# Softmax weights split in place, and the layer norm applied by ScalarE, in an attention and mixture-of-experts layer

### Which function is being tuned?

```python
def _layernorm(x, eps=1e-05):
    m = jnp.mean(x, axis=-1, keepdims=True)
    v = jnp.var(x, axis=-1, keepdims=True)
    return (x - m) / jnp.sqrt(v + eps)

# attention, on _layernorm(x)
q = (einsum('bnd,ed->bne', y, Wq) + bq)   # k and v alike, 16 heads of 64
att = softmax(einsum('bhqd,bhkd->bhqk', q, k) / 8, axis=-1)
out = einsum('bhqk,bhkd->bhqd', att, v)
x = x + einsum('bne,de->bnd', out, Wo) + bo
# experts, on _layernorm(x): 2 shared, 16 routed, the best 4 of each token gated
probs = softmax(xt @ router_w.T); topk_p, topk_i = top_k(probs, 4)
act = gelu(up_r) * gate;  x = x + shared + routed
```

### Which lines change?

The buffer of the float32 exponentials grows from four chunks to a whole pair, and the bf16 buffer of the high half is gone. The high half is now a view: the upper 16 bits of every float32, read as bf16 with a step of two elements (so it is cut off instead of rounded), by the subtraction and as TensorE's stationary operand. The layer norm's normalisation goes from VectorE to ScalarE, as `Identity` with a scale column (the power) and a bias column (minus mean times power), which VectorE makes; it stands at a later step of the pairs 2 and 10, and GpSimd's power stands two chunks later.

```diff
-ACT_AT = dict(gate_row=0, hi_k=1, w_hi=0, hi_q=6, v_hi=8, o_hi=12, rexp=1, ln_hi=0)
+ACT_AT = dict(gate_row=0, hi_k=1, w_hi=0, hi_q=6, v_hi=8, o_hi=12, rexp=1, ln=11, ln_hi=0)
...
-              gates1=3, gates2=4, gates3=10, gates4=11, x1=0, stats0=1, stats1=2, stats2=6, stats3=7, ln=9,
+              gates1=3, gates2=4, gates3=10, gates4=11, x1=0, stats0=1, stats1=2, stats2=6, stats3=7, ln=10,
...
-TAIL_ACT = dict(o_hi=0, ln_hi=6, rexp=8, gate_hi=9)
+TAIL_ACT = dict(o_hi=0, ln=5, ln_hi=6, rexp=8, gate_hi=9)
...
-        p32 = sb("p32", [P, 4, N], F32)
-        p_hi = sb("p_hi", [P, 2, NB, N], BF16)
+        p32 = sb("p32", [P, 2, NB, N], F32)
...
+        def p_hi(h, kc):
+            return p32[:, h, kc, :].bitcast(BF16).rearrange("p (n two) -> p n two", two=2)[:, :, 1]
...
-                    nc.gpsimd.tensor_tensor(p_lo[:, h, kc, :], p32[:, s % 4, :], p_hi[:, h, kc, :],
+                    nc.gpsimd.tensor_tensor(p_lo[:, h, kc, :], p32[:, h, kc, :], p_hi(h, kc),
                                             ALU.subtract).then_inc(S["plo_ok"], 1)
...
-                    if x % PAIRS == 2 and s == 2:
+                    if x % PAIRS == 2 and s == 4:
                         rstd_of(1 + x // PAIRS)
...
+            def ln_norm(n, src):
+                act.wait_ge(S["shift_ok"], n + 1)
+                if n > 0:
+                    act.wait_ge(S["xT"], n)
+                for t in range(NB):
+                    ins = act.activation(xn[:, t, :], src[:, t, :], ACT.Identity, scale=ln[:, 2, t:t + 1], bias=ln[:, 3, t:t + 1])
+                ins.then_inc(S["xn_ok"], 1)
+
             weights_hi(0)
+            ln_norm(0, y_tok[:, 0, :, :])
             weights_hi(1)
...
-                        if c >= 4:
-                            act.wait_ge(S["plo_ok"], c - 3)
-                        act.activation(p32[:, s % 4, :], ps_s[:, s % 2, :], ACT.Exp, scale=SCALE)
                         if kc == 0 and e >= 2:
                             act.wait_ge(S["pv"], e - 1)
-                        act.activation(p_hi[:, h, kc, :], ps_s[:, s % 2, :], ACT.Exp, scale=SCALE).then_inc(S["exp_ok"], 1)
+                        act.activation(p32[:, h, kc, :], ps_s[:, s % 2, :], ACT.Exp, scale=SCALE).then_inc(S["exp_ok"], 1)
...
+                    if x % PAIRS == 2 and at == place["ln"]:
+                        ln_norm(1 + x // PAIRS, y_tok[:, 1, :, :] if x == 2 else xw)
...
-            def ln_norm(n, src):
+            def ln_shift(n):
                 dve.wait_ge(S["rstd_ok"], n + 1)
-                if n > 0:
-                    dve.wait_ge(S["xT"], n)
-                for t in range(NB):
-                    ins = nc.vector.tensor_scalar(xn[:, t, :], src[:, t, :], ln[:, 0, t:t + 1], ln[:, 2, t:t + 1],
-                                                  ALU.subtract, ALU.mult)
-                ins.then_inc(S["xn_ok"], 1)
+                nc.vector.scalar_tensor_tensor(out=ln[:, 3, :], in0=ln[:, 0, :], scalar=-1.0, in1=ln[:, 2, :],
+                                               op0=ALU.mult, op1=ALU.mult).then_inc(S["shift_ok"], 1)
...
-                    ph, pl = p_hi[:, hv, kc, q], p_lo[:, hv, kc, q]
+                    ph, pl = p_hi(hv, kc)[:, q], p_lo[:, hv, kc, q]
```

More of the change, by code:

```diff
@@ L160, in preln_layer @@
         names = """ident selz gate_zero w_hi_ok w_lo_ok w_lo_pool warm_ok b_in rw_in rw_ok bv_ok b_turned b_out_ok
-            ones_ok pinit var_ok ln_chain rstd_ok xn_ok xT xT_hi_ok xT_lo_ok x1T_in
+            ones_ok pinit var_ok ln_chain rstd_ok shift_ok xn_ok xT xT_hi_ok xT_lo_ok x1T_in
             proj hi_ok lo_ok vproj vhi_ok vlo_ok smax max_ok mT mrow_ok mrow_in smax0 max0_ok mT0 mrow0_ok
@@ L420, in _ @@
                     o_hi(X - 1)
+                if k == TAIL_ACT["ln"]:
+                    ln_norm(3, ps_m[:, 1, :].rearrange("p (t d) -> p t d", d=D))
                 if k == TAIL_ACT["ln_hi"]:
@@ L447, in ln_stats @@
                 if part == 1:
+                    if n > 0:
+                        dve.wait_ge(S["xn_ok"], n)
                     nc.vector.tensor_tensor(mean, me, mo, ALU.add)
@@ L585, in _ @@
                 ln_stats(0, y_tok[:, 0, :, :], part)
-            ln_norm(0, y_tok[:, 0, :, :])
+            ln_shift(0)
             weights_lo(0)
@@ L650, in _ @@
                         if at == place["ln"]:
-                            ln_norm(n, src)
+                            ln_shift(n)
                     if x % PAIRS == 3 and at == place["ln_lo"]:
@@ L663, in _ @@
                         dve.wait_ge(S["exp_ok"], x * 8 + s + 1)
-                        nc.vector.tensor_tensor(p_lo[:, s // 4, s % 4, :], p32[:, s % 4, :], p_hi[:, s // 4, s % 4, :],
+                        nc.vector.tensor_tensor(p_lo[:, s // 4, s % 4, :], p32[:, s // 4, s % 4, :], p_hi(s // 4, s % 4),
                                                 ALU.subtract).then_inc(S["plo_dve"], 1)
@@ L707, in _ @@
                 if k == TAIL_DVE["norm"]:
-                    ln_norm(3, turned)
+                    ln_shift(3)
                 if k == TAIL_DVE["ln_lo"]:
```

### What did one profiled run look like?

One profiled execution on the slowest core, in us unless ns is written; L12 is line 12 of the kernel. 1 busy time (PEld: TensorE's weight loads), 2 busy tenths in 40 slices (PEclk: granted clock), 3 DMA queues, 4 the chain that ended last, 5 costly groups with the idle time before them and its releaser, 6 DMA issues.

```text
span 270.8 us, 6391 instructions; the slowest of 8 cores (264.8 to 270.8 us)
## 1 busy us (share of the span) xinstructions
PE 238.7 (88%) x2414; PEld 123.2 (45%) x2414; DVE 209.5 (77%) x382; ACT 195.1 (72%) x365; POOL 186.3 (69%) x172
## 2 busy tenths in 40 slices
PE   8387858997698999999999996899989998889794
PEld 2122224644355555455555544456546655334231
DVE  4768774789778788888888799788987635599795
ACT  2244665997479989999998987498979998426430
POOL 1504258699458797989989998368869896275472
PEclk9777995999599999999999999799999999999999
DMA  6222576435114434253232514031514000000011
GB/s 125 72 58 58 107 170 170 107 80 109 42 25 97 109 89 98 65 115 76 63 74 47 109 30 99 0 84 37 114 33 93 2 0 2 0 0 2 0 39 40
DMA packets 19197, 17.89 MB, mean 66 GB/s; under 512 B 3424, under 2 KB 17376, under 8 KB 19168
## 3 DMA queue, kind: packets, MB, share of 16 engines
q1 hardware_dynamic: 18880, 17.48, 28.5%
q10 hardware_dynamic: 288, 0.02, 0.1%
HBM read 4.35 MB, written 0.52 MB: 18 GB/s over the span
## 4 chain that ended last, share of the span: by engine, by line
PE 45%; DVE 21%; POOL 11%; SPq 8%; issue 6%; ACT 5%; DMA 3%; DVEq 0%; ACTq 0%; POOLq 0%
SPq L216 8%; POOL p_lo L299 7%; PE ps_s L905 6%; PE ps_s L899 5%; DVE xn L465 4%; PE ps_z L774 4%; PE ps_m L734 3%; PE ps_o L798 3%; PE ps_o L799 3%; PE ps_o L800 3%; DVE a L682 2%; PE ps_m L735 2%; PE ps_m L738 2%; DVE mx L525 2%; ACT p_hi L385 2%
## 5 line engine op out<-in xcount | busy, mean ns | idle before, releaser
L299 POOL TENSOR_TENSOR p_lo<-p,p_hi 128x512 bf16<-128x512 f32 x126 | 143.3, 1158 | 42.4 <-ACT p_hi L385 42.3
L382 ACT ACTIVATE p<-ps_s 128x512 f32<-128x512 f32 x128 | 77.8, 608 | 25.2 <-PE ps_s L905 23.0
L525 DVE TENSOR_REDUCE mx<-ps_z 128x2 f32<-128x1024 f32 x60 | 73.3, 1222 | 20.7 <-PE ps_z L774 20.6
L385 ACT ACTIVATE p_hi<-ps_s 128x512 bf16<-128x512 f32 x128 | 78.1, 610 | 0.0
L798 PE MATMUL ps_o<-vt,p_hi 128*128 128x65 bf16 x512 | 61.1, 195 | 0.7 <-POOL p_lo L299 0.5
L799 PE MATMUL ps_o<-vt,p_hi 128*128 128x64 bf16 x512 | 61.1, 196 | 0.0
L800 PE MATMUL ps_o<-vt,p_lo 128*128 128x65 bf16 x512 | 60.7, 194 | 0.0
L798 PEld LDWEIGHTS ps_o<-vt,p_hi 128*128 128x128 bf16 x512 | 49.0, 98 | 16.2 <-DVE o_sb L551 2.8
L799 PEld LDWEIGHTS ps_o<-vt,p_hi 128*128 128x128 bf16 x512 | 48.7, 99 | 12.8 <-issue 1.3
L905 PE MATMUL ps_s<-stack 65*128 65x512 bf16 x128 | 50.2, 392 | 1.7 <-DMA stack<-mrow 1.6
L899 PE MATMUL ps_s<-stack 128*128 128x512 bf16 x128 | 49.7, 388 | 0.0
(11 more groups left out here) (158 smaller groups left out, 383.4 us busy)
## 6 DMA issues: line engine op xcount, KB each, us to landing
stack<-h_stage SPq DMA_DIRECT2D x32, 128.0 KB, 2.5
stack<-l_stage SPq DMA_DIRECT2D x64, 64.0 KB, 2.1
stack<-h_stage SPq DMA_DIRECT2D x64, 64.0 KB, 2.0
w<-w SPq DMA_DIRECT2D x12, 256.0 KB, 4.3
y_tok<-y SPq DMA_DIRECT2D x2, 256.0 KB, 4.7
x1T<-yT SPq DMA_DIRECT2D x1, 512.0 KB, 4.3
outT<-o_st SPq DMA_DIRECT2D x4, 128.0 KB, 1.8
stack<-mrow SPq DMA_DIRECT2D x15, 2.0 KB
```

The costliest lines, as they stand in the source:

```text
L299: nc.gpsimd.tensor_tensor(p_lo[:, h, kc, :], p32[:, s % 4, :], p_hi[:, h, kc, :], ALU.subtract).then_inc(S["plo_ok"], 1)
L382: act.activation(p32[:, s % 4, :], ps_s[:, s % 2, :], ACT.Exp, scale=SCALE)
L385: act.activation(p_hi[:, h, kc, :], ps_s[:, s % 2, :], ACT.Exp, scale=SCALE).then_inc(S["exp_ok"], 1)
L525: nc.vector.tensor_reduce(mx[:, x % 2, :, t], ps_z[:, :, :], AX.X, ALU.max).then_inc(S["max_ok"], 1)
```

### How fast was the old version?

| what | before |
|---|---|
| time, median of 3 runs | 272.88 us (271.9 to 273.08) |
| profiled execution, its own time / span of the slowest core | 272.91 us / 270.8 us |
| spans of the 8 cores | 264.8 to 270.8 us |
| busy share PE / DVE / ACT / POOL | 88% / 77% / 72% / 69% |
| ScalarE exponentials, float32 / bf16 | x128, 608 ns / x128, 610 ns |
| GpSimd low half | x126, 1158 ns |
| value matmuls that load the high half | x1024, 195 ns; their weight loads 98 ns |
| busy in 96 to 140 us (44 us) | PE 43.83, DVE 36.69, ACT 41.62, POOL 39.22 us |
| starts of neighbouring value matmuls | 124.95, 124.99, 125.02, 125.05 us |
| starts of the two score matmuls of a chunk | 120.59 and 120.81 us |
| the four operations of the first layer norm on VectorE | 3.34 us, from 7.44 us |
| the same four in the tail | 1.36 us, from 243.84 us |

### Faster or slower?

Run time went down by 3.1%.

The changed kernel takes 264.95 us (median of 4 runs, 262.77 to 267.43) against 272.98 us for the kernel before (median of 4 runs): a ratio of 0.969 with the 95% interval 0.966 to 0.973, 8 us less.

The account below looks back on a forecast made before the run. The prediction took ScalarE to bound the steady pairs. From 272.9 us it took 5 us for the exponential and 6 us for the norms, added 1 us for the later power, and gave about 262.5 us, range 256.5 to 269 us.

Parts of the forecast that it names:

- the removed exponential: Second exponential of each key chunk on ScalarE: removing it cuts the steady period about 0.4 us, 5 us over some thirteen pairs.
- the two layer norms in the loop: Normalisations in the loop, moved from VectorE to ScalarE behind the value projection's split: 4 us gained together.
- the later power: GpSimd's power for the layer norm: waiting for it may take 1 us back.
- ScalarE sets the pace of the steady pairs: Steady pairs of 11.48 us: ScalarE is the limit, and eight second exponentials take 3.9 us of each pair.
- TensorE's need: TensorE's time in a steady pair, counted by starts: an estimated 10.7 us, so little of the removed 3.9 us reaches the end.
- The last two pairs stay near GpSimd's rate: Last two head pairs: they stay near the rate of GpSimd, which needs about 10.1 us a pair with the weight split.
- Moved to ScalarE, the four operations take about 1.2 us with a small shift on VectorE: Layer norm's four operations, 3.66 us on VectorE: about 1.2 us on ScalarE, behind the value projection's split.
- The first norm, before any attention: Layer norm at the start, moved to ScalarE: 1.5 to 2 us gained.
- The norm in the tail: Layer norm at the end, moved to ScalarE: nothing gained.
- A stepped weight load might be slower: 1,024 high-half loads on TensorE: 0.03 us more each is 30 us, about 288 us in all; chance near one in ten.

### Why the time fell by 8 us, and where the prediction's steps failed

The time forecast was 262.5 us (256.5 to 269 us); 264.95 us was measured. Direction and range held, but partly by luck. Three terms of the sum were wrong: the removed exponential was put at 5 us and is worth 2.8 us, and not where it was expected; the two layer norms in the loop were put at 4 us and are worth 9.8 us; the later power was put at a cost of 1 us and costs 5 to 6 us. These errors cancelled. (The sum as written, 272.9 - 5 - 6 + 1, is 262.9 us.)

Below, the interval of a head pair is the time on TensorE from the transposes of one pair's output to those of the next.

**The main cause** is the layer norm leaving VectorE. In two of the sixteen head pairs its four operations held VectorE for 4.5 and 3.7 us ahead of a split that TensorE waited for, so TensorE stood still for 4.0 and 3.2 us, and ran at half the granted clock for 6.8 and 3.4 us around the end of the stalls. With the norm alone on ScalarE, both exponentials kept, and GpSimd's power left at its old place, the kernel took 261.7 us against 272.65 us: 11 us by the medians, 10.2 us by the ratio 0.963. The two intervals fell from 18.55 and 16.67 us to 12.78 and 12.70 us. Filling TensorE's idle time in the kernel before with matmuls on zeros gave 267.91 us, so 4.7 us hang on the clock alone. It is the engine and not only the order: with the four operations still on VectorE but behind the split, the kernel took 270.73 us against 272.34 us, as the row maxima then came late in place of the split.

The full change keeps only part of this gain, because it also puts GpSimd's power two chunks later: with the power put back the changed kernel took 258.84 us against 264.9 us, so the late power costs 6.1 us (5.4 us by the intervals, 4.7 us by the ratios). The removed exponential adds 2.8 us (261.7 to 258.84 us). That 11 + 2.8 - 6.1 us comes out near the measured 8.0 us is no check, as the same runs stand on both sides. The check is that the intervals in the traces give 9.8 us for the two norms in the loop, 2.7 us for the exponential and 5.4 us for the late power.

Step by step:

- *ScalarE sets the pace of the steady pairs, and with one exponential less the period falls by 0.4 us, 5 us in all.* Wrong. ScalarE was busy 11.0 of 11.5 us, but TensorE set the pace: the interval is 11.43 us with two exponentials and with one. With 64 of the 96 value matmuls of a pair taken out of the kernel before it fell to 10.6 us, with both exponentials still there. The failed term is TensorE's need, put at 10.7 us. After the change TensorE is busy for 11.2 of 11.4 us in a steady pair. Four times a pair it computes two matmuls of 64 rows each for the row maxima; such a couple takes 0.32 us, and 0.1 us passes before it. Where a couple is counted as one matmul's 0.22 us, 0.8 us of a pair are missed, about what the estimate lacks.
- *The last two pairs stay near GpSimd's rate.* Wrong. The interval of pair 14 fell from 8.99 to 7.64 us, that of pair 12 from 11.59 to 10.84 us. With the second exponential put back, written to a buffer that nobody reads, pair 14 took 8.99 us again although GpSimd's subtraction stayed at 1.04 us; pair 12 took 11.23 us. So ScalarE's time counts in pair 14, where TensorE has no projections left to do, and in half of pair 12's gain. The exponential's 2.8 us come from pairs 12, 14 and 15 (2.5 us) and pair 8 (0.8 us), with 0.3 us from pairs 2 and 10, less 0.9 us by which pairs 1 and 9 became longer, for a reason that no run shows.
- *Moved to ScalarE, the four operations take about 1.2 us with a small shift on VectorE.* Low. On ScalarE they take 1.65 us, and the shift takes 1.00 us beside a GpSimd subtraction.
- *The norms in the loop give 4 us.* The mechanism was right and the size was off by more than two: with the power in place pairs 2 and 10 lose 5.8 and 4.0 us. Left out was the clock: filling the stalls with work alone took 2.6 and 1.6 us off the two intervals. In the Trainium skill, page "TensorE: Matmul & The Clock Gate", section "HAM oscillation — how this bites in real kernels", waits of the engine throw it back to the slow clock, so that the work after each wait starts slow. By that rule the fill with zeros had to help, and the run agrees (4.7 us), though in pair 10 the first 0.7 us after the wait still ran at full clock.
- *The wait for GpSimd's later power may take 1 us back.* The mechanism was right, the size far off: 5 to 6 us. The small operation on VectorE waits for the power and for GpSimd, the row maximum stands behind it, TensorE idles, and in pair 2 the granted clock is at 0.50 again. With two exponentials it was worse: the norm alone with the late power took 270.61 us, so about 9 of its 10 to 11 us were gone.
- *The first norm, before any attention, gives 1.5 to 2 us.* Right. Its high half starts at 10.02 us instead of 12.05 us. How much of this reaches the end is hidden by the scatter of the first 50 us, 4 to 5 us among the cores.
- *The norm in the tail gives nothing.* Nearly: from the last transposes to the end it is 40.2 us instead of 39.7 us, so it lost 0.5 us.
- *A stepped weight load might be slower.* It is not: 98 ns a load and 0.03 us between value matmuls, before and after. In the Trainium skill, page "TensorE: Matmul & The Clock Gate", section "Weight-path perf modes — Fast Weight Load (FWL) and DoubleRow", the fast load reads its chunks of columns packed or strided; this trace agrees.

The two halves of the change depend on each other. The exponential alone gave 2.9 us and the norm alone 1.6 us by their ratios, both together 8 us: one exponential less brings the chunk that the late power waits for forward. Seen without the runs with the early power, that looks as if the removed exponential were the cause.

### What carries over to other kernels?

When an engine is nearly as busy as the bound one, count the bound one's issue slots from its starts before giving a gain to the nearly full one: 0.7 us missed in a pair turned a gain of 5 us in the steady pairs into nothing. Look for the few places where TensorE stands still for some microseconds behind a small task on another engine, and count the slow clock that comes with them as well. When a task moves to another engine, keep its inputs as early as they were: the position of a 1 us operation was worth 5 to 6 us.

### What did the runs show of the hardware?

- Some of VectorE's operations on SBUF wait for GpSimd. In pair 10 of the kernel before, three normalisations of 128x128 took 1.18 to 1.19 us, each ending about 0.08 us after one of GpSimd's subtractions; the fourth began with GpSimd idle and took 0.34 us. Operations of the layer norm on four elements a partition took 0.15 us, or up to 1.15 us. On the eight cores of the profiled execution 24 of them took over 0.4 us before the change and 72 after it, and every one ended within 0.08 us of the end of a GpSimd operation. From PSUM in the tail the normalisation took 396 ns with GpSimd at work. On ScalarE it took 478 ns. The Trainium skill, page "GPSIMD Engine Reference", section "8. Key points", says that GpSimd shares its SBUF interfaces with VectorE and contends with two-port modes and with two SBUF inputs. That fits these rows; which of its two conditions holds for the normalisation is not shown.
- The subtraction on GpSimd takes 1040 ns when the high half is a view of the float32 tile, with the second exponential there or not, and 1158 ns when it is another tile. Why is open.
- The two falls to half clock in the loop of the kernel before stand differently to the stalls. In pair 10 TensorE issues nothing from 166.9 us until 170.2 us, starts again at full speed, and slows down at about 170.9 us. In pair 2 the clock falls at 68.5 us, while TensorE still stands until 69.8 us.
